# Product-key memory with six heads read densely and two gathered, instead of four and four

### What does this kernel compute?

```python
q = (x @ Wq_pk).reshape(b, n, P, HEADS, DIM_KEY).transpose(2, 0, 1, 3, 4)
sim = jnp.einsum('pbnhd,pkhd->pbnhk', q, pk_keys)
scores, idx = jax.lax.top_k(sim, PK_TOPK)                 # 16 of 64 on each side
index = idx[0][..., :, None] + (idx[1] * NUM_KEYS)[..., None, :]
score = scores[0][..., :, None] + scores[1][..., None, :]
final_scores, pk_idx = jax.lax.top_k(score, FINAL_TOPK)   # 16 of 256
kv_scores = jax.nn.softmax(final_scores, axis=-1)
k = jnp.einsum('bnhk,bnhkd->bnhd', kv_scores, keys_table[ind])
v = jnp.einsum('bnhk,bnhkd->bnhd', kv_scores, values_table[ind])
# then causal attention of Wq x over k and v, 8 heads, and Wo
```

### Which lines change?

DENSE goes from 4 to 6: a pair has 192 beats and 4 units of gathers. Each gather now waits for a beat (`pair_mm`) of its own, so that a unit's 16 gathers are spread over the beats ahead of its weighing. A chunk of 128 rows is now 4 rows of sub-keys by 32, and the table is laid out to fit: the ranks have 32 selectors as before, while the scores, split into a high and a low f16 piece already on VectorE, stand in four layouts that pack both pieces into the 128 rows of the contraction. A beat's scores then take two matmuls of 256 columns instead of one of 512 and one of 256. The maps of a dense head are made in p_g, in three fills that ScalarE copies out, instead of in p_f; the copies of the maps have 2 slots, the ring of weights 8 instead of 16 slots, LAG is 6 instead of 9.

```diff
-DENSE = 4
+DENSE = 6
 GATHERED = HEADS - DENSE
 PICKS = GATHERED * TOPK
 CHUNKS = SUBKEYS * SUBKEYS // 128
 BEATS = DENSE * CHUNKS
+HALF = SUBKEYS // 2
+
+
+LAYOUTS = 4
+PER_LAYOUT = CHUNKS // LAYOUTS
...
-EW_RING = 16
+EW_RING = 8
 PS_RING = 3
-MASK_AT = 3
-LAG = 9
+MASK_AT = 2
+LAG = 6
 RING = 4
+MOV_RING = 2
...
+PREP_AT = 10
+SELECT_END = CHUNKS * (DENSE - 1) + PREP_AT - 8
...
+def at_prep(d, beat):
+
+    return CHUNKS * ((d - 1) % DENSE) + PREP_AT + beat
+
+
+
+FILLS = ((2, 4), (4, 5), (0, 2))
+FILL_AT = (0, 2, 6)
...
+def at_sum(j, part):
+    return CHUNKS * ((j + 1) * DENSE // GATHERED - 1) + 22 + part
+
+
+WEIGH = min(0.95 * BEATS / (2 * GATHERED), (at_sum(0, 0) - 4) / 2) / (3 - RING // 2)
+
+
+def mov_slot(d):
+
+    return 2 if DENSE % 2 and d == DENSE - 1 else d % 2
...
 def at_weigh(m, part):
-    return 1 + SUM_STEP / 2 * (m + part / 4)
-
-
-def at_sum(j, part):
-    return 2 + SUM_STEP * (j + 1) + part
+    return at_sum(m // 2, 0) - 2 - WEIGH * (2 - m % 2 - part / 4)
+
+
+def at_gather(m, k):
+
+    return at_weigh(m, 0) - WEIGH * (1 - k / TOPK) - 6
...
+                                   + [(at_prep(d, FILL_AT[i] - 2 * (i == 2)), ("map", 3 * d + i))
+                                      for d in range(DENSE) for i in range(3)])]
...
+                    beat = BEATS * pair.n + int(at_gather(m, k))
+                    if not isinstance(beat, int) or beat > 0:
+                        hold(pool, pair_mm, beat)
...
-                V.tensor_tensor(below[:, p, :, s, :], sim[:, u, GATHERED:HEADS, :],
-                                tops[:, GATHERED:HEADS, 0:1].to_broadcast([T, DENSE, SUBKEYS]), ALU.subtract)
+                for d in range(DENSE):
+                    V.tensor_scalar(below[:, d, :], sim[:, u, GATHERED + d, :], tops[:, GATHERED + d, 0:1], FLOOR,
+                                    ALU.subtract, ALU.max)
+                V_sync()
+
+
+                halves = below[:, :, :].rearrange("t d (b i) -> t d b i", b=2)
+                places = pieces[pair.par][:, p, :, :, :].rearrange("t d (b1 b0) (w e i) -> t d b1 b0 w e i", b1=2, w=2, e=2)
+                for other in range(2):
+                    high, low = (places[:, :, other, :, w, 0, :] if s == 0 else places[:, :, :, other, w, 1, :]
+                                 for w in range(2))
+                    V.tensor_copy(high, halves)
+                V_sync()
+                for other in range(2):
+                    high, low = (places[:, :, other, :, w, 0, :] if s == 0 else places[:, :, :, other, w, 1, :]
+                                 for w in range(2))
+                    last = V.tensor_tensor(low, halves, high, ALU.subtract)
+                if u == 3:
+                    last.then_inc(pieces_ready, 1)
...
         def prepare(pair, d):
             for p in range(2):
-                yield at_prep(d, 2 * p)
+                yield at_prep(d, 3 * p - 6)
+                if p == 0 and positive(3 * DENSE * pair.n + 3 * d):
+                    dve.wait_ge(map_tr, 3 * DENSE * pair.n + 3 * d)
                 hot = rank_hot[p][:, :, :, :].rearrange("t r s (c i) -> t (r s) c i", i=2)
                 shape = [T, TOPK * SIDES, SUBKEYS // 2, 2]
                 g = DENSE * p + d
...
                                 rank_key[:, g, :, :, :].rearrange("t r s i -> t (r s) i")[:, :, None, :]
                                 .to_broadcast(shape), ALU.is_equal)
                 V_sync()
-                yield at_prep(d, 2 * p + 1)
+                yield at_prep(d, 3 * p - 4.5)
                 V.tensor_tensor(hot, hot, rank_val[:, g, :, :, :].rearrange("t r s i -> t (r s) i")[:, :, None, :]
                                 .to_broadcast(shape), ALU.mult).then_inc(ranks_ready, 1)
-            yield at_prep(d, 7)
-            dve.wait_ge(ranks_kept, DENSE * pair.n + d + 1)
-
-
-            V.tensor_scalar(mov[d][:, 1, :], p_f[:, 256:512], FLOOR, None, ALU.max)
-            V_sync()
-            V.scalar_tensor_tensor(mov[d][:, 2, :], p_f[:, 256:512], FLOOR, mov[d][:, 1, :], ALU.max, ALU.subtract
-                                   ).then_inc(mov_ready, 1)
...
         def prepare(pair, d):
-            yield at_prep(d, 5)
-            act.wait_ge(ranks_tr, DENSE * pair.n + d + 1)
-            A.copy(mov[d][:, 0, :], p_f[:, 0:256]).then_inc(ranks_kept, 1)
+            for part, (first, last) in enumerate(FILLS):
+                yield at_prep(d, FILL_AT[part] + 1)
+                act.wait_ge(map_tr, 3 * DENSE * pair.n + 3 * d + part + 1)
+                A.copy(mov[mov_slot(d)][:, first:last, :].rearrange("q a t -> q (a t)"),
+                       p_g[:, 0:2 * T * (last - first)]).then_inc(bank_free, 1)
...
         def prepare(pair, d):
-            for p in range(2):
-                yield at_prep(d, 2 + 2 * p)
-                if p == 0 and d == 0:
-                    hold(pe, sim_ready, 4 * pair.n + 4)
-                if p == 0 and d > 0:
-                    hold(pe, mov_ready, DENSE * pair.n + d)
-                hold(pe, ranks_ready, 2 * DENSE * pair.n + 2 * d + p + 1)
-                TR(p_f[:, 256 + T * p:256 + T * p + T], below[:, p, d, :, :].rearrange("t s i -> t (s i)"), ident[:, :])
-                for r in range(TOPK):
-                    last = M(p_f[:, T * p:T * p + T], rank_hot[p][:, r, :, :].rearrange("t s i -> t (s i)"), ident_h[:, :],
-                             start=(r == 0), stop=(r == TOPK - 1))
-            last.then_inc(ranks_tr, 1)
+            for part, (first, last) in enumerate(FILLS):
+                use = bank_use(pair, "map", 3 * d + part)
+                if part < 2:
+                    yield at_prep(d, FILL_AT[part])
+                    if d == 0 and part == 0:
+                        hold(pe, pieces_ready, pair.n + 1)
+                    if positive(use):
+                        hold(pe, bank_free, use)
+                else:
+                    for p in range(2):
+                        yield at_prep(d, FILL_AT[part] - 2 + 2 * p)
+                        if p == 0:
+                            hold(pe, bank_free, use)
+                        hold(pe, ranks_ready, 2 * DENSE * pair.n + 2 * d + p + 1)
+                        for r in range(TOPK):
+                            M(p_g[:, T * p:T * p + T], rank_hot[p][:, r, :, :].rearrange("t s i -> t (s i)"),
+                              ident_h[:, :], start=(r == 0), stop=(r == TOPK - 1))
+                for a in range(max(first, 1), last):
+                    for p in range(2):
+                        at = 2 * T * (a - first) + T * p
+                        last_mm = M(p_g[:, at:at + T], pieces[pair.par][:, p, d, a - 1, :], ident_h[:, :],
+                                    start=True, stop=True)
+                last_mm.then_inc(map_tr, 1)
...
             d = c // CHUNKS
             if c % CHUNKS == 0:
-                hold(pe, mov_ready, DENSE * pair.n + d + 1)
+                hold(pe, bank_free, bank_use(pair, "map", 3 * d + 2) + 1)
             last_user = c - PS_RING if c >= PS_RING else max(k for k in range(BEATS) if k % PS_RING == c) - BEATS
             if positive(BEATS * pair.n + last_user + 1):
                 hold(pe, dense_e_ready, BEATS * pair.n + last_user + 1)
             bank = p_s[c % PS_RING]
-            sel = pair_sel[:, c % CHUNKS, :]
-            M(bank[:, :], sel, mov[d][:, 0:2, :].rearrange("q a t -> q (a t)"), start=True, stop=False,
-              skip_group_check=True)
-            M(bank[:, 2 * T:4 * T], sel, mov[d][:, 2, :], start=False, stop=True, skip_group_check=True
+            layout, k = divmod(c % CHUNKS, PER_LAYOUT)
+            M(bank[:, 0:2 * T], rank_sel[:, c % CHUNKS, :], mov[mov_slot(d)][:, 0, :], start=True, stop=True)
+            M(bank[:, 2 * T:4 * T], piece_sel[:, k, :], mov[mov_slot(d)][:, 1 + layout, :], start=True, stop=True
               ).then_inc(pair_mm, 1)
...
-        "dense_t": table.reshape(HEADS, CHUNKS, 128, KV)[GATHERED:].transpose(0, 2, 1, 3),
+        "dense_t": table.reshape(HEADS, 2, 8, 4, 2, HALF, KV)[GATHERED:].transpose(0, 3, 5, 1, 4, 2, 6)
+                        .reshape(DENSE, 128, CHUNKS, KV),
```

More of the change, by code:

```diff
@@ L77, in spread @@
     return {name: first + (last - first) * k / max(len(names) - 1, 1) for k, name in enumerate(names)}
-PREP_BEATS = 8
 TAIL_END = LAG + 3
-FRONT_AT = PREP_BEATS * (DENSE - 1) + 1
-TOKENS_END = FRONT_AT + 0.25 * BEATS
+FRONT_AT = 2
+TOKENS_END = FRONT_AT + 0.27 * BEATS
 FRONT = spread(FRONT_AT, TOKENS_END,
@@ L88 @@
                "root3 xh2 xh2_tr xh2_copy")
-SELECT_END = BEATS - 1.5
+PREP_AT = 10
+SELECT_END = CHUNKS * (DENSE - 1) + PREP_AT - 8
 def at_select(us):
-    return TOKENS_END + 1 + (SELECT_END - TOKENS_END - 1) * us / 71.0
+    return TOKENS_END + 5 + (SELECT_END - TOKENS_END - 5) * us / 66.0
 def at_unit(u, us):
     return at_select(6.6 * u + us)
[L101 to L105, removed]
+def at_prep(d, beat):
+    return CHUNKS * ((d - 1) % DENSE) + PREP_AT + beat
+FILLS = ((2, 4), (4, 5), (0, 2))
+FILL_AT = (0, 2, 6)
```

(94 more changed lines are left out.)

### What did one profiled run look like?

One profiled execution on the slowest core, in us unless ns is written; L12 is line 12 of the kernel. 1 busy time (PEld: TensorE's weight loads), 2 busy tenths in 40 slices (PEclk: granted clock), 3 DMA queues, 4 the chain that ended last, 5 costly groups with the idle time before them and its releaser, 6 DMA issues.

```text
span 21716.3 us, 277117 instructions
## 1 busy us (share of the span) xinstructions
PE 12875.4 (59%) x67936; PEld 9012.6 (42%) x67936; DVE 10154.0 (47%) x43072; ACT 8712.4 (40%) x23491; POOL 8187.8 (38%) x8223
## 2 busy tenths in 40 slices
PE   4555565656556565656655565556555565656556
PEld 3444444434444444444444444434444444444444
DVE  4444444444444544545444444444454544545443
ACT  2433444434444343444433444434444443434434
POOL 3333333333433334333334333343433334333332
PEclk8777777777777777777777777777777777777777
DMA  1111111111111111111111111111111111111111
GB/s 50 52 51 51 51 52 51 52 51 50 53 51 51 51 51 52 52 51 51 52 51 52 51 52 51 51 52 51 53 51 52 52 50 52 51 51 52 51 51 44
DMA packets 595741, 1109.74 MB, mean 51 GB/s; under 512 B 183248, under 2 KB 200144, under 8 KB 594000
## 3 DMA queue, kind: packets, MB, share of 16 engines
q0 software_dynamic: 262144, 537.40, 9.7%
q1 hardware_dynamic: 314192, 547.90, 8.7%
q10 hardware_dynamic: 17696, 4.46, 0.1%
HBM read 1084.90 MB, written 4.19 MB: 50 GB/s over the span
## 4 chain that ended last, share of the span: by engine, by line
PE 39%; issue 26%; another core or an unknown queue 14%; DVE 10%; ACT 9%; DVEq 2%; ACTq 0%; POOL 0%; POOLq 0%
PE p_d L1276 10%; PE p_g L1320 8%; PE p_s L1263 5%; ACT ew L1025 4%; PE p_f L1246 3%; PE p_s L1265 3%; ACT gath L1067 2%; DVE ew L812 2%; PE p_x L1429 2%; ACT prob L1112 1%; PE p_x L1369 1%; DVE top_i L665 1%; DVE sim L657 1%; PE p_f L1232 1%
## 5 line engine op out<-in xcount | busy, mean ns | idle before, releaser
L554 POOL DMA_INDIRECT gath<-in_table,idx x8192 | 8170.8, 997 | 13358.6 <-PE p_g L1320 6792.5
L1025 ACT ACTIVATE ew<-p_s 128x512 f32<-128x512 f32 x8192 | 4791.4, 604 | 10588.8 <-remote 5850.2
L1276 PE MATMUL p_d<-ew,tab 128*128 128x256 f32 x16384 | 5496.0, 420 | 2150.2 <-ACT dense_t_sb L1030 1191.2
L812 DVE SCALAR_TENSOR_TENSOR ew<-ew 128x256 f32<-128x256 f32 x8192 | 3333.2, 422 | 7252.6 <-issue 3739.9
L1263 PE MATMUL p_s<-mov,pair_sel 128*128 128x512 f16 x8192 | 3421.5, 418 | 3340.7 <-issue 2646.8
L1276 PEld LDWEIGHTS p_d<-ew,tab 128*128 128x128 f32 x16384 | 2784.2, 212 | 3456.3 <-issue 2695.2
L1067 ACT ACTIVATE gath<-gath,kv_w 128x128 f32<-128x128 f32 x8192 | 2864.8, 408 | 0.0
L1263 PEld LDWEIGHTS p_s<-mov,pair_sel 128*128 128x128 f16 x8192 | 876.7, 107 | 4116.4 <-issue 3920.3
L1265 PE MATMUL p_s<-mov,pair_sel 128*128 128x256 f16 x8192 | 2416.7, 295 | 95.6 <-issue 94.3
L1320 PE MATMUL p_g<-gath,ident 128*128 128x256 f32 x8192 | 2046.3, 394 | 7.2 <-issue 7.1
L1320 PEld LDWEIGHTS p_g<-gath,ident 128*128 128x128 f32 x8192 | 1607.4, 199 | 292.3 <-issue 60.2
(11 more groups left out here) (230 smaller groups left out, 13704.5 us busy)
## 6 DMA issues: line engine op xcount, KB each, us to landing
tab<-in_dense_t SPq DMA_DIRECT2D x2048, 256.0 KB
gath<-in_table,idx POOLq DMA_INDIRECT x8192
xin<-in_x SPq DMA_DIRECT2D x64, 128.0 KB
out<-h_out ACTq DMA_DIRECT2D x64, 64.0 KB
row_consts<-in_rows SPq DMA_DIRECT2D x1, 548.0 KB, 4.3
w_sb<-in_w SPq DMA_DIRECT2D x1, 512.0 KB, 5.9
w_sb<-in_w ACTq DMA_DIRECT2D x1, 256.0 KB, 4.6
gath<-in_wqpk_t SPq DMA_DIRECT2D x1, 256.0 KB, 5.4
```

The costliest lines, as they stand in the source:

```text
L554: G.indirect_dma_start(out=gath[:, slot, k, :], out_offset=None, in_=table[:, :], in_offset=bass.IndirectOffsetOnAxis(ap=idx[pair.par][:, ...
L812: V.scalar_tensor_tensor(ew[:, c % EW_RING, 2 * T:4 * T], ew[:, c % EW_RING, 0:2 * T], CHOSEN, ew[:, c % EW_RING, 2 * T:4 * T], ALU.is_gt, ...
L1025: A.activation(ew[:, c % EW_RING, :], p_s[c % PS_RING][:, :], ACT.Exp).then_inc(dense_e_ready, 1)
L1276: last = M(p_d[:, 0:2 * T], tab[:, u % TAB_RING, i, :], ew[:, c % EW_RING, 2 * T:4 * T], start=(k == 0), stop=(k == CHUNKS - 1))
```

### How long did it take before?

| | us |
|---|---|
| time, median of 3 (lowest to highest) | 21703.4 (21675.12 to 21723.11) |
| the profiled execution | 21718.09, span 21716.3 |
| TensorE (PE) busy | 12875.4 (59%) |
| VectorE (DVE) busy | 10154.0 (47%) |
| ScalarE (ACT) busy | 8712.4 (40%) |
| GpSimd (POOL) busy | 8187.8 (38%) |
| mean granted TensorE clock | 0.761 of full |

### What was expected?

Gathers, not an engine, were taken as the bound: without the 5,850 us stall 15,870 us remain; 5,160 for added beats, less 1,010 and 1,020, gives 19,000; a higher clock 16,530; hand-overs (350) 16,900 us, range 15,500 to 18,800.

### Did it help?

The edit saved 26.8% of the run time.

The changed kernel takes 15889.5 us (median of 8, 15879.65 to 15898.04) against 21701.59 us of the kernel before beside it (median of 8): a ratio of 0.7322, with a 95% interval of 0.7315 to 0.733. That is faster by 5,812 us, and inside the stated range; the forecast was 16,900 us.

A forecast was written before the change was run, and what follows sets the result against it.

The forecast's parts named there:

- the reading of ScalarE's wait: ScalarE's 5,850 us before an exponent, read as weighings waiting for landing rows; taken as gone, leaving 15,870 us.
- the hand-overs of the bank: 18 fills of p_g a pair, handed from TensorE to ScalarE and back, at 0.3 us each: 350 us added.
- The term of the added beats: On TensorE, 4,096 new beats of two score matmuls and a product, 1.26 us each: 5,160 us added.
- a clock of 0.9: TensorE's mean clock expected without the stalls, up from 0.761, shrinking its busy time by 2,470 us.
- The slow case: Masks, exponents and bank hand-overs keep beats at 1.94 us, so 12,288 take 23,800 us; chance of slower 0.06.

### Why the time was forecast nearly, and for the wrong reason

**The main cause of the gain is the pace of the gathers, more than their number.** The forecast was 16,900 us; 15,890 were measured. In the kernel before, 32 gathers at a time went out back to back, one every 1.25 us, and the longer such a series ran, the more TensorE, VectorE and ScalarE were held up together: they were all idle at once for 5,848 us, 5,109 of them within these series, against 196 us in the changed kernel. With a beat for each gather and nothing else changed, the kernel before fell from 21,453 to 16,592 us, a gain of 4,861 us; the whole change gained 5,812. From the other side, the changed kernel without those waits took 19,781 us, 3,892 more; against the kernel before beside it, at 21,587 us, the smaller number of gathers and the rest of the change were then worth 1,806 us. The wait works as a brake: a gather goes out only when TensorE has come to a certain beat, so a long series can't run on while the engines stand.

**What failed: the reading of ScalarE's wait.** The forecast took 5,850 us, in which ScalarE stood before an exponent with a release that the trace calls remote, for weighings that wait until their rows have landed. With the gathers left as they were but nothing reading or awaiting their rows, the kernel took 21,503 us beside 21,587: next to nothing gained, and the wait was 6,203 us. The sign against that reading stood in the trace before: gaps of 0.5 to 1.9 us inside runs of matmuls and searches that have no wait between them and read nothing that a DMA brings. The profile puts them down to "issue"; the forecast did not mention them and left them in the sum.

**The size of that term.** It was one engine's row of a hold-up of all engines, and that it came near the time in which all of them were idle (5,848 us) was luck. Without any gathers the kernel before takes 13,450 us beside 21,453, so their price was 8,003 us rather than 5,850. In the forecast's own terms, TensorE's idle time was to fall from 8,841 to 3,341 us (5,850 less, 350 more for the hand-overs of the bank); it fell to 2,523. That is 818 of the 1,010 us by which 16,900 was too high.

**The term of the added beats was nearly right.** Two score matmuls of 256 columns and a product were priced at 1.26 us a beat at the old mean clock, and TensorE's busy time, at a clock of 0.9, at 13,533 us. It measured 13,374 at 0.937. Scaled to 0.9 as the forecast did, that is an estimated 13,924, so the work was 3% larger than reckoned and the higher clock hid it. Both levels of the clock are seen in the stretches: in the kernel before 0.50, or 1.2 GHz, from 10,080 to 10,100 us, where the engines stood, and 1.00, or 2.4 GHz, from 10,280 to 10,300 us, where they had run on. With fewer stands the mean clock rose from 0.761 to 0.937.

**The hand-overs of the bank cost little.** 350 us were allowed for the preparation in the bank of the sums. ScalarE's copies of the maps waited 655 us for TensorE, but TensorE waited only 19 us for such copies to free the bank ahead of its map matmuls.

**The slow case did not come.** It had the old pace of 1.94 us a beat stay, which would have given 23,800 us. The pace is 15,897 over 12,288 or 1.29 us. VectorE, at 76%, did become a near limit: in the selection (8,061 to 8,196 us) it is busy for 88 to 96% of each stretch, while TensorE ranges from 65 to 94%.

**Six dense heads need the pace, and leave room for it.** With four dense heads and all else as changed the kernel took 18,361 us: 16 gathers are then asked for within 9 beats, which GpSimd issues back to back for long runs. The kernel before with nothing but its gathers paced, 16 over 14.75 beats, took 16,592. That the spread makes the difference is argued from the timeline; the two kernels also differ in the form of the chunk and the place of the preparation, and these were not run apart. So it stays open how the last part, from 16,592 to 15,890 us, divides between the number of dense heads, the narrower scores and the new place of the preparation.

**Also open is what carries the hold-up.** It does not go with bytes: rows of 128 instead of 512 bytes left the time at 21,580 us beside 21,453. Whether it goes with the number of gathers, with the rows in each or with GpSimd's issuing was not run apart. Nor does the length of a series alone set it: from 12 to 16 us into a series of 16 or more gathers without a pause, TensorE, VectorE and ScalarE were all idle for 41% of the time in the kernel before, but for 2% when the gathers were paced and nothing else was changed.

A late supply of instructions could leave gaps inside runs without waits. The Trainium skill, in "Runtime: NRT & Kernel Launch", section "Instruction fetch mechanics", says that an engine's instructions come by DMA in blocks of 16 KiB over the sequencer's own queue, and that the cost of crossing to the next block is mostly hidden. The trace agrees on the blocks for one of the two instruction queues: it moved 11.96 MB in 730 packets, 16.4 KB each (the other 8.02 MB in 979, 8.2 KB each). But the trace of the kernel before speaks against this supply as the cause. TensorE and ScalarE stood from 10,074 to 10,090 us, and from 10,186 to 10,198 us TensorE went through a run of expert matmuls with gaps of up to 1.85 us; no instruction packet moved in either stretch. Of the 328 stands of more than 3 us in which TensorE, VectorE and ScalarE were all idle, only 11 ended within 1 us after such a packet had landed.

The Trainium skill, in "SBUF — State Buffer", section "Who interferes with whom", has VectorE and GpSimd share a pair of ports and lock each other out, while ScalarE and TensorE have ports of their own. That alone can't explain the trace: in the kernel before TensorE stood in the middle of a run of matmuls with no wait between them.

### What carries over to other kernels?

A gather that is issued early is not free: a long run of indirect DMAs (32 back to back here) can hold up engines that never read its rows, so spread the run and tie each gather to the progress of the consumer (here one semaphore wait each, worth 4,861 us by itself). Before a wait with an unnamed release is put down to data, look for gaps inside runs of instructions that have no wait at all; if several engines show them at the same time, that points to a common cause. The quickest test is to keep the suspected transfers and let nothing depend on them.

### What did the runs show of the hardware?

Gathers of 128 rows each, issued back to back by GpSimd in series of 32 (0.94 us each and 0.30 us between), brought TensorE, VectorE and ScalarE to a stand: all three were idle at once for 1% of the first 4 us of a series and for 71% of the time from 24 to 28 us into it, at a DMA share of only 0.20 to 0.28 in the stretches shown. A series of 17 in the kernel before with paced gathers left TensorE busy for 18.86 of 24 us, so the length of a series alone does not set the stand. The price of the long series was 0.98 us for each gather (8,003 us over 8,192); with rows of 128 instead of 512 bytes the kernel took as long (21,580 us against 21,453). Paced, the same 8,192 gathers still cost 16,592 - 13,450 = 3,142 us, 0.38 us each. In the changed kernel, with mostly 0.9 to 3.4 us of idle time between them, 4,096 gathers leave no such stand in the stretches looked at:

```profile
8133.47 1.15 POOL L601 DMA_INDIRECT gath<-in_table,idx  x1 [2.90 <-PE p_s L1334]
8136.54 0.95 POOL L601 DMA_INDIRECT gath<-in_table,idx  x1 [1.92 <-PE p_s L1334]
8138.36 0.95 POOL L601 DMA_INDIRECT gath<-in_table,idx  x1 [0.87 <-PE p_s L1334]
```
